# A transformer layer with attention and routed experts on one core: another beginning, the sinks' products at the end of attention, experts' weights split early

## The chip, the core and the metric

The kernel runs on one core of a Trainium2 chip. The core has a matrix engine (TensorE, PE in the profile), a vector engine (VectorE, DVE), a scalar engine (ScalarE, ACT), a general engine (GpSimd, POOL) and a queue engine that mostly starts transfers (SyncE, SP). They run their own instruction streams and wait for each other by semaphores. The metric is the device time of one launch in microseconds, lower is better.

## The reference, cut to what matters

x is 2048 tokens by 256. A vector c gives six rows (shift, scale and gate for each half of the layer).

```
mod = silu(c) @ wmod                       # sa, ca, ga, sb, cb, gb; gates pushed away from 0
h = layernorm(x) * (1 + ca) + sa
x = x + ga * attention(h)
h = layernorm(x) * (1 + cb) + sb
x = x + gb * experts(h)

# attention: 16 heads of 128, q and lk with rmsnorm and rope over half of the head
w  = softmax((h @ Wc + bc) in blocks of 16 tokens)   # the pooling weights
entries = sum over each block of w * h               # 128 compressed entries
ck, cv = rope(rmsnorm(entries @ Wk + bk)), entries @ Wv + bv
ctx_c = softmax(q.ck (causal), q.sink_k) @ (cv, sink_v)
ctx_l = softmax(q.lk over the last 128 tokens) @ (h @ Wlv + blv)
out = 0.5 * (ctx_c + ctx_l) @ Wo + bo

# experts: top 4 of 16, each 256 -> 176 -> 256 with silu, and one shared of 704 for all tokens
```

The sinks' share of the output is linear in the sinks' probabilities: it is the probabilities (17 columns, with one for the bias) times a small matrix, called sink_out, of 17 rows by 256: sink_v times Wo for each head, and the biases.

## The kernel before

Products that need more than one pass are made of split operands: a weight or an activation is copied to a rounded high part, and the rest is its low part, so that three fast products stand for one. ACT usually makes the high part, DVE the low part.

**The beginning** (lines 160 to 533 here) is a block of its own. PE makes the modulation rows (L341), DVE the layer norm's statistics (L445) and the centred x (L131), PE turns it (L137), ACT applies scale and shift (L302) and leaves hT, the normalised x with features on the partitions. PE multiplies hT by Wc spread over 128 columns (L358), so that every partition has all 2048 logits; DVE and POOL do softmax and the weighted sums on full width (L496 to L508). POOL makes the tables for the rotation (L409 to L412) and the first group's low weights (L424). The sinks' matrix comes from sink_v set on diagonals and the gated Wo, in four groups of four heads (L377, L484). Last come the compressed keys (L513 to L533). Then the block ends, and all engines meet.

**Attention** is a second block: 64 units, 4 groups of 4 heads by 16 tiles of 128 tokens, in a software pipeline of steps. In step u PE scores unit u, turns the probabilities of unit u-1, makes its context and output, and turns and projects units u+1 and u+2. Functions step, score, turn_probs, context, output, project for PE, and inverses, bias, low_parts, accumulate for DVE, are written out in the order in which they run. Ahead of the first step stand units 0 and 1: the projections (L658 to L660), bias (L882), rotation. The biases of all groups (bias_qk), the first weight chunk and the mask are asked for by SP when the block begins, since their place was used for other things in the beginning.

**The experts** are a third block. It ends the attention's residual with sink_prob times sink_out (L1269), normalises again, routes, computes the shared expert and then 79 tiles of 128 routed rows. Rows are read from memory by SP (load_xs, L1224), at most 8 tiles ahead: the load for tile t waits until the result of tile t-8 has been added in memory by POOL (add_rows, L1537). In turn i of the loop, PE turns tile i+2, makes gate and up of tile i+1 and turns the activation of tile i, then its down product of tile i-1. ACT takes h_high(i+2), silu(i+1), a_high(i); DVE h_low(i+2), act_mul(i+1), a_low(i), weigh_y(i-1). The 16 experts' weights are split to high and low parts in place: seven during the shared expert, nine (7 to 15) inside the loop, after turn t of ACT as the table late_at has it; the weights of 7, 8 and 9 are asked for at the loop's start, the others at a place in SP's row of loads that late_load gives. From tile 7 on PE waits until its tile's own expert is split, a number computed from a register (L1366).

## Time and profile before

| | us |
|---|---|
| median of 3 runs | 1320.95 (1316.76 to 1321.51) |
| the profiled execution | 1320.1 |
| its span, first to last instruction | 1318.2 |
| beginning, to the first score | 95.3 |
| attention, from there to the last output product | 825 |
| from there to the routed tiles | 168 |
| routed tiles | 195 |
| adding up and storing | 34 |

The span is the time between the first and the last recorded instruction; 1.9 us of the execution lie around it. PE is busy for 1176.3 us, DVE for 986.2, ACT for 889.4, POOL for 536.4. fp32 products of PE appear as two rows each in the trace.

### The profile page before, as it was taken

Reading aid. Unit: us, or ns where it says so; the run is one execution under the profiler, and the core shown is the slowest. Engines: PE = TensorE matmul, PEld = TensorE weight load, DVE = VectorE, ACT = ScalarE, POOL = GpSimd, SP = SyncE. Lnnn points to the kernel's source line nnn. Section 1 sums busy time; section 2 is a strip of 40 time slices with the busy share of each in tenths; the row PEclk is TensorE's granted clock in tenths of the full one; section 3 lists DMA queues with packets and bytes.
Section 4 is the critical chain, followed back from the end, with each engine's and each line's share of the span. In section 5 each row is a group of like instructions: output and inputs, shape, how many; then the busy total and the mean of one; then the engine's idle time right before and its main releaser. Section 6 shows DMA issues by size and latency. Waiting matters only on the chain. (4 is left out here: it accounts for less than half of the span.)

```text
span 1318.2 us, 24350 instructions
## 1 busy us (share of the span) xinstructions
PE 1176.3 (89%) x7447; PEld 1015.5 (77%) x7447; DVE 986.2 (75%) x2559; ACT 889.4 (67%) x3196; POOL 536.4 (41%) x426
## 2 busy tenths in 40 slices
PE   4469999999999999999999999997788978989990
PEld 2247888888888888888888888886467867778880
DVE  5857878888788887878888777784886556777773
ACT  1338898989989899998988888885322324444430
POOL 4523433343333333433334333331107764666661
PEclk7789999999999999999999999998689988999995
DMA  7035111111111111111100000000104537776768
GB/s 236 33 124 172 37 29 38 29 36 29 36 39 29 36 29 36 38 30 36 29 16 3 0 2 1 1 1 7 74 1 154 179 129 175 150 147 127 117 106 269
DMA packets 79454, 90.95 MB, mean 69 GB/s; under 512 B 14177, under 2 KB 73826, under 8 KB 78946
## 3 DMA queue, kind: packets, MB, share of 16 engines
q1 hardware_dynamic: 61650, 66.64, 16.7%
q0 software_dynamic: 14448, 19.31, 8.5%
q10 hardware_dynamic: 3232, 3.46, 0.8%
q8 instruction: 64, 1.05, 0.3%
q14 instruction: 60, 0.49, 0.1%
HBM read 65.89 MB, written 40.66 MB: 81 GB/s over the span
## 5 line engine op out<-in xcount | busy, mean ns | idle before, releaser
L800 ACT ACTIVATE prob<-psum,nmx,rstd_q 128x256 f32<-128x256 f32 (+16 forms) x512 | 242.7, 520 | 0.0
L1057 POOL TENSOR_TENSOR prob<-prob,inv 128x512 f32<-128x512 f32 x64 | 83.0, 1297 | 293.0 <-DVE inv L923 293.0
L658 PE MATMUL psum<-w_split,h_now 128*128 128x512 f32 x384 | 158.0, 411 | 8.4 <-DVE h_now L978 7.9
L1061 POOL TENSOR_TENSOR rstd<-ms_eps,half_const 128x4 f32<-128x4 f32 x64 | 88.5, 1382 | 181.4 <-DVE ms_eps L889 181.4
L1537 POOL DMA_INDIRECT acc<-y_out,xs_t x79 | 123.5, 1563 | 85.5 <-DVE y_out L1774 81.0
L780 ACT ACTIVATE squares<-qk_tok 128x128 f32<-128x128 f32 x512 | 152.1, 304 | 3.4 <-DVE qk_tok L882 3.1
L659 PE MATMUL psum<-w_split,h_now 128*128 128x512 f32 x384 | 152.2, 396 | 0.0
L660 PE MATMUL psum<-w_split,h_now 128*128 128x512 f32 x384 | 152.2, 396 | 0.0
L713 PEld LDWEIGHTS psum<-probT,v_ring 128*128 128x128 f32 x1024 | 119.7, 192 | 13.0 <-ACT probT L822 12.8
L713 PE MATMUL psum<-probT,v_ring 128*128 128x128 f32 x1024 | 127.1, 277 | 0.0
L800 ACT ACTIVATION_READ_ACCUMULATOR prob<-psum,nmx,rstd_q 128x1 f32 x512 | 122.0, 238 | 0.0
L658 PE MATMUL psum<-keys,qT 128*128 128x266 f32 (+15 forms) x256 | 108.6, 424 | 0.0
L698 PE MATMUL psum<-ident,prob 128*128 128x128 f32 (+7 forms) x768 | 106.0, 275 | 2.7 <-DVE prob L926 2.5
L780 ACT ACTIVATION_READ_ACCUMULATOR squares<-qk_tok 128x1 f32 x512 | 98.9, 193 | 0.0
L1530 POOL DMA_INDIRECT xs<-rows,idx x64 | 69.5, 1086 | 72.0 <-DVE idx L1675 52.8
L698 PEld LDWEIGHTS psum<-ident,prob 128*128 128x128 f32 (+7 forms) x768 | 89.9, 135 | 5.8 <-DVE prob L926 2.7
L658 PEld LDWEIGHTS psum<-w_split,h_now 128*128 128x128 f32 x384 | 72.5, 189 | 21.3 <-issue 6.7
L1069 POOL TENSOR_TENSOR rstd<-ms_eps,half_const 128x4 f32<-128x4 f32 x64 | 66.4, 1037 | 51.4 <-DVE ms_eps L891 51.4
L822 ACT COPY probT<-psum 128x512 f32<-128x512 f32 x128 | 68.8, 588 | 26.4 <-PE psum L698 26.2
L660 PEld LDWEIGHTS psum<-w_split,h_now 128*128 128x128 f32 x384 | 72.5, 189 | 17.6
L882 DVE TENSOR_TENSOR qk_tok<-psum,bias_qk 128x1024 f32<-128x1024 f32 x64 | 77.9, 1216 | 5.8 <-DMA bias_qk<-in_bias_qk 5.1
L682 PE MATMUL psum<-mask,ident_b 128*128 128x266 bf16 (+15 forms) x256 | 79.7, 311 | 2.7 <-ACT prob L800 2.7
(287 smaller groups left out, 3637.2 us busy)
## 6 DMA issues: line engine op xcount, KB each, us to landing
xs<-in_pads SPq DMA_DIRECT2D x45, 273.0 KB, 3.4
xs_t<-xs SPq DMA_DIRECT2D x79, 136.5 KB, 2.6
x_acc<-in_w_ex SPq DMA_DIRECT2D x9, 608.0 KB, 5.6
w_stage<-in_w_groups SPq DMA_DIRECT2D x48, 96.0 KB, 1.9
acc<-in_pads SPq DMA_DIRECT2D x2, 2176.0 KB, 13.8
stage<-in_w_ex SPq DMA_DIRECT2D x7, 608.0 KB, 4.5
sh_raw<-in_w_sh SPq DMA_DIRECT2D x1, 2304.0 KB, 9.0
x_acc<-in_x SPq DMA_DIRECT2D x2, 1024.0 KB, 14.5
```

The source lines that it names most:

```text
L658: t.matmul(out, lhs[1], rhs[0], start=start, stop=False)
L659: t.matmul(out, lhs[0], rhs[0], start=False, stop=False)
L660: last[0] = t.matmul(out, lhs[0], rhs[1], start=False, stop=stop)
L682: t.matmul(out, ident_b[:], mask[:, i, 0:n], start=True, stop=False)
L698: ins = t.transpose(psum[0:n, t_banks[c], h * P:(h + 1) * P], prob[:, h, lo:lo + n], ident[:])
L713: t.matmul(psum[:, V_BANK, h * P:(h + 1) * P], v_ring[:, c, h * HD:(h + 1) * HD], probT[:, c, h, :], start=False, stop=True, skip_group_ch ...
L780: ins = a.activation(squares[:, h, :], qk_tok[:, m, h, :], ACT.Square, accum_out=ms[:, m, h:h + 1])
L800: ins = a.activation(prob[:, h, lo:hi], psum[:, SC_BANK + h, lo:hi], ACT.Exp, bias=nmx[:, c, h:h + 1], scale=rstd_q[:, h:h + 1], accum_out ...
L882: v.tensor_tensor(qk_tok[:].rearrange("p m h d -> p (m h d)"), psum[:, 0:2, :].rearrange("p a b -> p (a b)"), bias_qk[:, group_of(u), :], ...
L1057: g.tensor_tensor(prob[:, heads, at], prob[:, heads, at], bc(inv[:, 0, heads], 2, 2 * P), ALU.mult).then_inc(s["prob_ready"], 1)
L1061: g.tensor_tensor(rstd[:, 0, :], ms_eps[:, 0, :], half_const[:, 0:HG], ALU.pow).then_inc(s["rstd_ready"], 1)
L1537: g.indirect_dma_start(acc[i % NACC][:], bass.IndirectOffsetOnAxis(ap=xs_t[:, i % NXS, ROW - 1:ROW].bitcast(U32), axis=0), y_out[:, i % NY ...
```

## The change

Beginning and attention are one block now. In the beginning

- x is first in SP's queue, and nearly all loads stand in one row ahead of the units;
- the centred x is kept for all 16 tiles (xhat), half of it made by ACT; the logits are made on DVE, one multiply-and-reduce per tile against Wc times scale, in two parts of 8 tiles; one small turn on PE brings them to 16 partitions, where the softmax is done;
- the entries are tiny products of xhat with block-diagonal weights on PE; the tables of the rotation are products of cosines and sines with diagonal matrices on PE;
- the first weights' high parts are made by POOL, the low parts by DVE, in three pieces, and unit 0's projections stand between the turns; unit 0's rotation and unit 1's projections stand ahead of the compressed keys' end;
- the sinks' matrix isn't made there. Wo is loaded again after the 48th unit's projections into the place of the weights of a group that is done, DVE sets sink_v on its diagonals in unit 60 (sink_values), and PE makes the 16 products behind the last output product of the loop (sink_shares).

In the routed stage the nine late experts are split after turns 0, 2, 3, 5, 6, 8, 9, 11 and 12 instead of 3, 9, 15 and so on to 51, and the tile i waits for min(i, 15) + 1 split experts, a constant.

```diff
-                    def logits(n):
-                        pe.wait_ge(wc_ready, 1)
-                        pe.wait_ge(hT_ready, n + 1)
-                        for k in range(KH):
-                            last = nc.tensor.matmul(psum[:, n, :], wc_rep[:, k, :], hT[:, k, n * TG:(n + 1) * TG],
-                                                    start=(k == 0), stop=(k == KH - 1))
-                        last.then_inc(logits_done, 1)
...
-                    def sink_share(g):
-                        pe.wait_ge(wo_ready, g + 1)
-                        for h in range(HG):
-                            last = nc.tensor.matmul(psum[:, 4, 0:HID], sv_bias[:, g * HG + h, :], wo_gated[:, wo_buf[g], h, :],
-                                                    start=(g == 0 and h == 0), stop=(g == NG - 1 and h == HG - 1))
-                        last.then_inc(wo_used, 1)
-                    sink_share(0)
-                    sink_share(1)
...
+                    load(x_acc[:, at, :], "x", x_in[half], d["x"].rearrange("(t p) n -> p t n", p=P)[:, at, :])
+                wmod = d["wmod"].rearrange("(k p) n -> p k n", p=P)
+                load(w_mod[:, 0, :, :], "wmod", wmod_in[0], wmod[:, :, 0:512])
+                load(trigT, "trigT", trig_in)
+                load(w_diag, "w_diag", trig_in)
+                load(ident[:], "ident", ident_in)
+                load(w_first, "w_first", wfirst_in)
+                load(wc_rep, "wc", wc_in, d["wc"].partition_broadcast(P))
+                load(b_c, "bc", wc_in, d["bc"].partition_broadcast(P))
+                load(bmask, "bmask", wc_in)
+                load(rows, "rows", kv_in, d["rows"].partition_broadcast(P))
+                load(bias_qk[:, 0, :], "bias_qk", s["bias_in"], d["bias_qk"][0].partition_broadcast(P))
+                for n in range(1, 3):
+                    load(w_mod[:, n, :, :], "wmod", wmod_in[n], wmod[:, :, n * 512:(n + 1) * 512])
+                load(w_kv[:, 0, :, :], "Wk", kv_in, d["Wk"].rearrange("(k p) n -> p k n", p=P))
+                load(w_kv[:, 1, :, :], "Wv", kv_in, d["Wv"].rearrange("(k p) n -> p k n", p=P))
+                load(trig_c, "trig_c", kv_in)
+                load(sink_kT, "sink_kT", sink_in)
+                load(ident_b[:], "ident_b", identb_in)
+                load(wo_first, "Wo", wo_in, d["Wo"][0:GW, :].rearrange("(h p) n -> p h n", p=P))
+                sp.wait_ge(bo_zeroed, 1)
+                load(sink_out[BIAS_ROW:BIAS_ROW + 1, :], "bo", sink_in)
+                load(mask[:], "mask", s["mask_in"])
+                chunk(0)
...
+                sp.wait_ge(s["v_projected"], NPRE)
+                sp.wait_ge(s["qk_biased"], NPRE)
+                for g in range(NG):
+                    load(wo_raw[:, g * HG:(g + 1) * HG, :], "Wo", s["sv_in"], d["Wo"][g * GW:(g + 1) * GW, :].rearrange("(h p) n -> p h n", p=P))
+                load(sink_vT, "sink_vT", s["sv_in"])
+                load(blvT, "blvT", s["sv_in"])
...
+                def sink_shares():
+                    pe.wait_ge(s["sv_set"], 1)
+                    for h in range(NH):
+                        ins = t.matmul(psum[:, K_BANK, 0:HID], sv_bias[:, h, :], wo_raw[:, h, :], start=(h == 0), stop=(h == NH - 1))
+                    ins.then_inc(s["sv_used"], 1)
...
+                def entries(tiles):
+                    n = C // NT
+                    for i in tiles:
+                        for k in range(KH):
+                            ins = t.matmul(psum[:, 5, k * C + i * n:k * C + (i + 1) * n], xhat[:, i, k * P:(k + 1) * P], wblk[:, i, :], start=True, stop=True)
+                    return ins
+                pe.wait_ge(c_spread, 1)
+                modulation(0, 0)
+                pe.wait_ge(trig_in, 32)
+                tables(0)
+                pe.wait_ge(ident_in, 16)
+                pe.wait_ge(mod_raw, 1)
+                for c in range(2):
+                    for k in range(KH):
+                        col = (c * KH + k) * (P // 2)
+                        ins = t.transpose(psum[0:P, 3, col:col + P // 2], mod_a[0:P // 2, c, k * P:(k + 1) * P], ident[0:P // 2, 0:P // 2])
+                ins.then_inc(mod_turned, 1)
+                turn(0)
+                tables(1)
+                turn(1)
+                project(0, (1,))
+                tables(2)
+                project(0, (0,))
+                turn(2)
+                project(0, (2,))
+                tables(3)
+                turn(3)
+                pe.wait_ge(lg_out, 1)
+                t.transpose(psum[0:NT, 3, 384:512], lg_s[:, 1, :], ident[:]).then_inc(lg_turned, 1)
+                pe.wait_ge(tables_ready, 4)
+                modulation(1, 6)
+                modulation(2, 7)
+                pe.wait_ge(wts_ready, 1)
+                t.transpose(psum[:, 3, 288:288 + NT], pool_b[0:NT, :], ident[0:NT, 0:NT]).then_inc(wts_turned, 1)
+                pe.wait_ge(blk_ready, 1)
+                pe.wait_ge(hT_ready, 4)
+                entries(range(NT // 2))
+                pe.wait_ge(mod_out, 2)
+                turn_qk(0)
+                entries(range(NT // 2, NT)).then_inc(ent_done, 1)
+                project(1, (1,))
+                pe.wait_ge(ent_ready, 1)
+                pe.wait_ge(kv_in, 64)
+                for m in range(2):
+                    for k in range(KH):
+                        ins = t.matmul(psum[:, 3, m * HD:(m + 1) * HD], entT[:, k, :], w_kv[:, m, k, :], start=(k == 0), stop=(k == KH - 1))
+                ins.then_inc(kv_done, 1)
+                pe.wait_ge(s["v_out"], 1)
+                project(1, (0, 2))
+                pe.wait_ge(ck_ready, 1)
+                t.transpose(psum[:, 3, 256:256 + C], ck[:, 1, :], ident[:]).then_inc(ck_turned, 1)
+                pe.wait_ge(keys_low, 1)
+                pe.wait_ge(identb_in, 16)
+                run_steps(step)
+                sink_shares()
+                turn_probs(NU - 1, t_order[:1], False)
+                pe.wait_ge(s["sink_sum"], 1)
+                turn_probs(NU - 1, t_order[1:], False)
+                context(NU - 1, False)
+                output(NU - 1, False)
...
+                def logits(tiles):
+                    for i in tiles:
+                        if i >= 2:
+                            dve.wait_ge(lg_summed, i - 1)
+                        v.tensor_tensor_reduce(lg_junk[:, i % 2, :], xhat[:, i, :], wc_mod, 1.0, 0.0, ALU.mult, ALU.add, lg_s[:, 0, i:i + 1]).then_inc(lg_summed, 1)
...
+                logits(range(NT // 2))
+                for n, m in enumerate((1, 0, 2)):
+                    dve.wait_ge(first_high, n + 1)
+                    at = slice(m * KH * GW, (m + 1) * KH * GW)
+                    v.tensor_tensor(w_split[:, 0, 1, at], w_first[:, at], w_split[:, 0, 0, at].bitcast(F32), ALU.subtract).then_inc(first_low, 1)
+                    if n == 0:
+                        low_h(0)
+                dve.wait_ge(xhat_ready, 2)
+                logits(range(NT // 2, NT))
+                dve.wait_ge(lg_summed, NT)
+                v.tensor_scalar(lg_s[:, 1, :], lg_s[:, 0, :], lg_c, b_c[:, 0:1], ALU.add, ALU.add).then_inc(lg_out, 1)
+                dve.wait_ge(s["bias_in"], 16)
+                bias(0)
...
+                def sink_values():
+                    dve.wait_ge(s["v_projected"], NPRE)
+                    v.memset(sv_bias, 0.0).then_inc(s["sv_zeroed"], 1)
+                    dve.wait_ge(s["sv_zeroed"], 1)
+                    dve.wait_ge(s["sv_in"], 16 * (NG + 2))
+                    v.tensor_copy(sv_bias[:, :, BIAS_ROW], blvT)
+                    v.tensor_copy(sv_bias.rearrange("p h t -> p (h t)")[:, 0:(NH - 1) * (P + 1) + 1:P + 1], sink_vT).then_inc(s["sv_set"], 1)
+                def sink_evac():
+                    dve.wait_ge(s["sv_used"], 1)
+                    v.scalar_tensor_tensor(sink_out[:], psum[:, K_BANK, 0:HID], 0.5, sink_out[:], ALU.mult, ALU.add).then_inc(s["sink_sum"], 1)
+                def sink_gate():
+                    dve.wait_ge(s["sink_sum"], 1)
+                    v.tensor_tensor(sink_out[:], sink_out[:], gates[:, 0, :], ALU.mult).then_inc(s["sink_sum"], 1)
...
+                low_weights(0)
+                run_steps(step)
+                sink_evac()
+                inverses(NU - 1)
+                keep_sink(NU - 1)
+                sink_gate()
+                low_probs(NU - 1)
+                low_ctx(NU - 1)
+                accumulate(NU - 1)
...
+                pool.wait_ge(wfirst_in, 16)
+                for m in (1, 0, 2):
+                    at = slice(m * KH * GW, (m + 1) * KH * GW)
+                    g.tensor_scalar(w_split[:, 0, 0, at], w_first[:, at], 1.0, 0.0, ALU.mult, ALU.add).then_inc(first_high, 1)
...
-            late_at = {6 * k + 3: NPREX - 1 + k for k in range(E - NPREX + 1)}
-            late_load = {6 * k + NXS + 4: NPREX + 2 + k for k in range(E - NPREX - 2)}
+            late_at = {3 * (k // 2) + 2 * (k % 2): NPREX - 1 + k for k in range(E - NPREX + 1)}
+            late_load = {t + NXS + 1: e + 3 for t, e in late_at.items() if e + 3 < E}
...
-                        pe.wait_ge(f["ex_low"], i + 1 if i < NPREX - 1 else e_at[i] + 1)
+                        pe.wait_ge(f["ex_low"], min(i, E - 1) + 1)
```

What the DVE does at the end of attention. Before, the last unit's inverses come straight behind the sum of the unit ahead (inv are the inverse sums, sink_prob the sinks' probabilities):

```order
L990 TENSOR_TENSOR x_acc<-x_acc,psum 128x256 [waits out_done]
L923 RECIPROCAL inv<-sums 128x8 [waits exps_done]
L926 TENSOR_TENSOR prob<-prob,inv 128x4x128 [waits inv_ready]
L931 TENSOR_TENSOR sink_prob<-prob,inv 128x4 [waits inv_ready]
L968 TENSOR_TENSOR probT_ent<-psum,probT_ent 128x512 [waits p_ready]
```

and now the sum over the sinks' products stands between them:

```order
L887 TENSOR_TENSOR x_acc<-x_acc,psum 128x256 [waits out_done]
L938 SCALAR_TENSOR_TENSOR sink_out<-psum,sink_out 128x256 [waits sv_used]
L820 RECIPROCAL inv<-sums 128x8 [waits exps_done]
L823 TENSOR_TENSOR prob<-prob,inv 128x4x128 [waits inv_ready]
L828 TENSOR_TENSOR sink_prob<-prob,inv 128x4 [waits inv_ready]
L943 TENSOR_TENSOR sink_out<-sink_out,gates 128x256 [waits sink_sum]
```

What moved: L938, with its wait for PE's products, stands ahead of the last unit's inverses on DVE.

What SP does in the routed stage (xs_t are the tiles' rows, x_acc the place of a late expert's raw weights). Before, after the first eight rows and three experts:

```order
L1224 DMA xs_t<-xs 128x273 x5
L1214 DMA x_acc<-in_w_ex 128x1216
L1224 DMA xs_t<-xs 128x273 x6
L1214 DMA x_acc<-in_w_ex 128x1216
L1224 DMA xs_t<-xs 128x273 x6
L1214 DMA x_acc<-in_w_ex 128x1216
```

and now:

```order
L1263 DMA xs_t<-xs 128x273 x2
L1253 DMA x_acc<-in_w_ex 128x1216
L1263 DMA xs_t<-xs 128x273 x2
L1253 DMA x_acc<-in_w_ex 128x1216
L1263 DMA xs_t<-xs 128x273
L1253 DMA x_acc<-in_w_ex 128x1216
L1263 DMA xs_t<-xs 128x273 x2
L1253 DMA x_acc<-in_w_ex 128x1216
L1263 DMA xs_t<-xs 128x273
L1253 DMA x_acc<-in_w_ex 128x1216
L1263 DMA xs_t<-xs 128x273 x2
L1253 DMA x_acc<-in_w_ex 128x1216
```

What moved: experts 10 to 15 stand behind the row loads of tiles 9, 11, 12, 14, 15 and 17, which wait for the adds of tiles 1, 3, 4, 6, 7 and 9; before they stood behind tiles 12, 18, 24 and on.

## Rows read from the trace of the kernel before

**Rows 1.** The page: TensorE's granted clock in 40 slices of the span, in tenths.

```profile
PEclk7789999999999999999999999998689988999995
```

**Rows 2.** Stages: us from:to, length, busy us (instructions) by engine, PE clock, DMA share, GB/s.

```profile
0.00:70.70 70.70, 30.46 (x93) 18.43 (x94) 51.94 (x79) 17.34 (x21) 34.83 (x23) 0.72 0.40 125
70.70:95.30 24.60, 16.18 (x62) 12.31 (x62) 11.18 (x34) 7.03 (x32) 4.00 (x4) 0.84 0.40 158
95.30:908.50 813.20, 803.27 (x5354) 704.20 (x5353) 648.99 (x1598) 724.73 (x2814) 299.34 (x252) 1.00 0.11 30
1089.00:1284.00 195.00, 179.68 (x1176) 160.25 (x1176) 143.81 (x568) 85.06 (x246) 118.63 (x76) 0.97 0.72 137
...
```

**Rows 3.** The same view, of three shorter stretches.

```profile
25.00:30.00 5.00, 2.58 (x11) 2.21 (x12) 5.00 (x9) 1.45 (x2) 5.00 (x4) 0.50 0.87 263
...
1090.00:1096.00 6.00, 4.68 (x16) 3.86 (x17) 1.83 (x10) 1.43 (x4) 0.00 (x0) 0.51 0.87 265
...
1235.00:1280.00 45.00, 43.93 (x297) 39.40 (x296) 32.79 (x138) 19.37 (x60) 30.87 (x20) 1.00 0.72 118
```

**Rows 4.** Timeline of the beginning: start us, us, engine, line, operation, count.

```profile
20.97 2.70 DVE L445 BATCH_NORM_STATS2 stats<-x_acc 128x6 f32<-128x256 f32 x8
...
24.72 4.58 DVE L131 TENSOR_SCALAR work<-x_acc,ln_mean,ln_rstd 128x256 f32<-128x256 f32 x8
...
36.56 1.64 DVE L466 SCALAR_TENSOR_TENSOR gates<-gate_tmp,gates 128x512 f32<-128x512 f32 x1
38.23 2.67 DVE L131 TENSOR_SCALAR work<-x_acc,ln_mean,ln_rstd 128x256 f32<-128x256 f32 x8
...
49.19 3.62 PE L377 MATMUL psum<-wo_gated,bias_qk 128*128 128x256 f32 x16
...
60.59 7.63 POOL L424 TENSOR_TENSOR w_split<-w_mod,w_split 128x3072 fp32r<-128x3072 f32 x1
```

**Rows 5.** Timeline from the compressed keys' bias to the first score.

```profile
70.72 0.28 DVE L513 TENSOR_TENSOR ck<-psum,rows 128x128 f32<-128x128 f32 x1
...
76.77 0.90 DVE L1030 TENSOR_TENSOR keys<-ckT,keys 128x128 fp32r<-128x128 f32 x4 [0.37 <-ACT keys L864]
...
82.79 1.22 DVE L882 TENSOR_TENSOR qk_tok<-psum,bias_qk 128x1024 f32<-128x1024 f32 x1 [5.12 <-DMA bias_qk<-in_bias_qk]
...
95.29 0.29 PE L682 MATMUL psum<-mask,ident_b 128*128 128x266 bf16 x1
```

**Rows 6.** Timeline of the last unit of attention.

```profile
909.98 0.20 DVE L923 RECIPROCAL inv<-sums 128x8 f32<-128x8 f32 x1 [1.01 <-ACT prob L800]
...
910.96 0.66 PE L698 MATMUL psum<-ident,prob 128*128 128x128 f32 x4 [2.46 <-DVE prob L926]
```

**Rows 7.** Transfers by tile: issuer, operation, count, KB of each, us from issue to landing.

```profile
bias_qk<-in_bias_qk SPq DMA_DIRECT2D x1, 2048.0 KB, 7.1
```

**Rows 8.** Tile x_acc from 1090 to 1230: durations in ns, min/median/max; landings in us.

```profile
L1470 ACT CAST w_ex<-x_acc x9: 1208/1211/1214, 1103.4 to 1223.4; 128x1216 fp32r<-128x1216 f32 x9
...
L1706 DVE TENSOR_TENSOR w_ex<-x_acc,w_ex x9: 1157/1158/1159, 1107.0 to 1227.1; 128x960 fp32r<-128x960 f32 x9
...
DMA to landing us min/median/max: 4.3/5.6/8.1
```

**Rows 9.** Timeline of POOL and SP in the routed stage: adds of tiles 0, 2, 3, 12, 78.

```profile
1100.35 1.61 POOL L1537 DMA_INDIRECT acc<-y_out,xs_t  x1 [19.55 <-DVE y_out L1774]
...
1104.68 1.56 POOL L1537 DMA_INDIRECT acc<-y_out,xs_t  x1 [0.71 <-DVE y_out L1774]
1106.80 1.61 POOL L1537 DMA_INDIRECT acc<-y_out,xs_t  x1 [0.57 <-DVE y_out L1774]
...
1129.59 1.56 POOL L1537 DMA_INDIRECT acc<-y_out,xs_t  x1 [0.65 <-DVE y_out L1774]
...
1286.37 1.55 POOL L1537 DMA_INDIRECT acc<-y_out,xs_t  x1 [0.30 <-DVE y_out L1774]
...
1104.32 0.33 SPq L1224 DMA_DIRECT2D xs_t<-xs  x1
```

1514 lines of the change are left out of this document (718 added, 796 removed).

## The prediction

> **What bounds the kernel now.** I read the page first, then a table of the stages, then the timelines of the two stages that the change rewrites. The page's row of PE's clock is full nearly everywhere; it falls in the first slices, between attention and experts, and at the end, where PE stands still [rows 1]. The stage table says why [rows 2]: up to 70.7 us PE works 30.46 and the busiest engine is DVE with 51.94; from there to the first score at 95.3 nobody is busy for more than 16 of 24.6; then come 813.2 us in which PE works 803.27; among the routed experts (1089 to 1284) it works 179.68 of 195. So attention is PE's, and the change leaves its loop alone. What can move is the beginning, the last unit of attention, and the routed stage, where PE has 15 us to lose or win.
>
> **The beginning.** It ends where PE starts the first score, at 95.29 [rows 5]. I follow the new order to the same instruction.
>
> Up to the compressed keys' projection, whose bias DVE adds at 70.72 [rows 5]. In the new order DVE is again the longest line, so I sum DVE, with waits where another engine is later:
> - x is first in the queue. A load of 2048 KB into an idle queue lands after 7.1 us [rows 7], so x's halves are there by about 5.7 and 8.5. Two groups of statistics at 2.70 us, each with some 1.0 of small steps (the gap from 23.67 to 24.72) [rows 4], from 5.7 on: 13.0.
> - Centring 8 tiles: 2.67 us where POOL rests, 4.58 where it works [rows 4]. POOL works for part of it: 3.7, at 16.7.
> - 8 logits of 128x256 by multiply and reduce, which the trace hasn't at this size. Lower bound: the 0.33 of one centring of that size; upper bound: the 1.64 of a gate step of twice the size beside a busy POOL [rows 4]. I take 0.55, near the lower one, whose size it has. With the products that prepare Wc: 6.8, at 23.5.
> - Three low parts of the first weights, 128x1024, at 1.22 (the bias, same size [rows 5]) to 1.6, and one of 256: 4.8, at 28.3. They need POOL's high parts: POOL took 7.63 for a subtraction of all 3072 columns [rows 4], so its third piece is ready near 25 if the weights landed at 17.5.
> - Eight more logits, their sum, the first bias: 5.8, at 34.1. PE is then later: table products, unit 0's projections and four groups of turns end near 36, and ACT's copies behind them release DVE at 37.7. This wait of 3.6 is my least sure term.
> - Softmax on 16 partitions, rotation, mean squares, with two trips to ACT and PE: 7.6, at 45.3. The gates (4 steps of 128x512, 0.7 to 1.64), the first Wo, low keys and queries: 8.7, at 54.
> - PE has meanwhile made the modulation's rest, 32 tiny entry products and a third of unit 1's projection: the compressed projection is ready at about 55.3, against 70.7.
>
> From there to the first score. Before, 24.6 us: 6.95 to finish the compressed keys (70.72 to 77.67), then DVE waits for the 2048 KB of biases, asked for only when the block begins [rows 5, 7], then unit 0's rotation and unit 1's projection run alone. In the new order all that is done before; the 6.95 are left: first score at 62.2. What is late next is unit 1's bias, begun 1.2 us ahead of the first score before, and behind it now: 1.5. The beginning gives 95.3 - 62.2 - 1.5 = 31.6. Bounds: the second half alone is 17.6 less the 1.5, and 5 more is the least for a DVE that has lost its full-width softmax; at the most DVE's line shrinks by 7 (logits at 0.35, no wait for PE): 21 to 39.
>
> Where POOL works without a break (5.00 of 5 us from 25 to 30 [rows 3]), DVE's centring goes at 0.57 a piece instead of 0.33, but both go on. The Trainium skill ("SBUF — State Buffer", the table of terms) says more: the two arbitrate for one port pair, and the loser fully blocks. By that rule the first logits would stand behind POOL's three high parts, up to 7.6 us, which makes 1310. The rows show stretching, not a full stop, so I keep my sum.
>
> **The sink products** leave the beginning (inside the above) and come behind the last scores: 16 of 128x256. Eight took 3.62 on PE [rows 4], so 7.24. PE is free from 908.5, and before waited 2.46 for DVE's product [rows 6]. DVE now stands at the sinks' sum ahead of the last inverses: 908.5 + 7.24 + 0.5 = 916.2, against 909.98 when the inverses began. Queued behind that wait are the last normalising, on ACT and POOL, and all of PE's last unit. Loss 6.3; not under 4.5 (PE kept busy may keep its clock), not over 8. Clearing the sinks' matrix on DVE in unit 60 is 2048 columns, some 2.2 us, in a step where DVE works 649 of 813 [rows 2]: 0.2, and 2 if no gap lies there.
>
> **The routed stage.** Two things change.
>
> The register. From the seventh tile on PE computed what to wait for. Ahead of that two adds lie 2.12 apart (1104.68, 1106.80) [rows 9]; in the last quiet stretch 20 tiles take 45 us, 2.25 each [rows 3]. PE has no other gap there, so I price a tile at 2.13 from now on; if the register isn't the cause, it stays at 2.25.
>
> The splits. One costs ACT 1.21 and DVE 1.16 and a small piece [rows 8], before and after; but all nine now stand in 13 tiles, and the loads of experts 10 to 15 stand on SP behind row loads that wait for an add eight tiles back. Call S(i) the time of POOL's add for tile i; S(0) = 1100.35, and SP's next row load went out 3.97 behind it [rows 9]. A weight load is 0.4 more to issue and 5.6 to land [rows 8]: it is there at S(j) + 10.0. ACT wants it in turn i at S(i-1) - 1.3; if it has to wait until A, the next add comes at A + 3.85 (split, high and low part, product, weighing).
> - Expert 7, turn 0, lands near 1099.0: S(0) = 1102.9. Experts 8 and 9, turns 2 and 3, cost 1.1 each, since DVE has 1.7 of its own in 2.13: S(1) = 1104.6, S(3) = 1110.2, S(4) = 1113.5.
> - Expert 10, turn 5, behind S(1): 1114.6, S(5) = 1118.5. Expert 11, turn 6, behind S(3): 1120.2, S(6) = 1124.1. Expert 12: no wait.
> - Expert 13, turn 9, behind S(6): 1134.1, S(9) = 1138.0. Expert 14: no wait.
> - Expert 15, turn 12, behind S(9): 1148.0, S(12) = 1151.9.
>
> Before, S(12) was 1129.59: 22.3 later. From there to the last add, 1286.37 [rows 9], the kernel before took 156.8 for 66 tiles; 66 at 2.13 are 140.6: 16.2 given back. PE stands still twice for some 5 us and may fall to its lower clock, as it ran from 1090 to 1096 [rows 3]: 1 more. Net 7 lost. Bounds: no wait at all, 10 won; tiles at 2.25 and loads of 8.1, 18 lost.
>
> The nine weight loads take 4.3 to 8.1 us, median 5.6 [rows 8]. The Trainium skill ("DMA: Bandwidth & Descriptors", Anatomy of one DMA) prices one at about 2.0 us fixed plus its bytes at 436 GB/s; an estimate from that page is 3.4. By that rule each wait shrinks by 2.2 and the sum is about 1295. Rows and adds share the wires here, so I keep the row.
>
> **Sum**, against the profiled execution's 1320.1: 1320.1 - 31.6 + 6.3 + 0.2 + 7 = 1302.0. The median of the runs shown is 1320.95, 0.1% above, less than I can place.
>
> **Rivals.**
> - B, the routed stage wins. If every load comes in time, S(12) is 1100.35 + 12 x 2.13 + 9 x 1.1 = 1135.8, 6.2 late, against 16.2 given back: 10 won, 1285. For it: a load landed in 4.3. Against it: the order on SP.
> - C, the beginning gives only 20: POOL stretches DVE's line, and the lower clock PE's [rows 1]. The rest as forecast: 1314.
> - D, slower. The six late loads run one behind the other, each behind an add that needed the one before: 4.0 + 0.4 + 8.1 + 3.85 = 16.4 a load, 98 for six, where the seven tiles up to S(12) took some 17 before. 81 later and 16 given back are 65 lost, and the time is 1360. It decides once the stage loses over 32. For it: expert 13 hangs on 11, and 15 on 13. Against it: 10, 12 and 14 hang on adds long past.
> - E, the beginning doesn't start as it says: the first score waits for something I gave no time, the mask or the first weight chunk, last of some 9 MB in SP's queue. At the 288 GB/s of the 2048 KB load that is 32 us, far ahead of 62. If it still came at 78: 1318.
>
> **Chances.** Forecast 0.45, B 0.22, C 0.18, E 0.09, D 0.06. A measurement of this kernel tells 0.5% (6.6 us) from no change. Faster by more: the forecast, B and nearly all of C: 0.84; within: the rest of C and most of E: 0.09; slower: D and a sliver of E: 0.07. The range holds B and C and leaves out E and D: 1284 to 1316.
>
> **What would show it.** The compressed bias on DVE near 55 and the first score near 62; below 50 or above 70 my line of DVE is wrong. At the end of attention, 16 products without a break and some 8 us between the last output product and the next turn. In the routed stage, ACT waiting for a weight load four times, 2 to 7 us each, and tiles 2.13 apart behind the fifteenth. The forecast is wrong altogether if attention's 813 us change or no such waits show.

## The result and the profile after

The changed kernel takes 1311.99 us (median of 10 runs, 1306.34 to 1316.02), the one before 1319.36 beside it (1314.84 to 1321.51). The ratio is 0.9946, 95% interval 0.9931 to 0.9962: faster, by 7.4 us where I forecast 18. The time is inside my range of 1284 to 1316, but the gain is less than half of the forecast. The profiled execution spans 1308.8 us, the one before 1318.2.

The page's row of TensorE's clock, against [rows 1]:

```profile
PEclk8789999999999999999999999998899978899995
```

Stages of the changed kernel, columns as in [rows 2]: to the first score, the first step, the other steps up to the last score, and the routed tiles.

```profile
0.00:67.50 67.50, 47.77 (x201) 38.03 (x201) 39.14 (x128) 25.43 (x64) 15.01 (x17) 0.82 0.42 144
67.50:82.80 15.30, 9.31 (x42) 7.66 (x42) 9.49 (x24) 9.51 (x42) 4.13 (x4) 0.78 0.66 185
82.80:873.50 790.70, 785.40 (x5255) 689.89 (x5254) 637.65 (x1571) 709.66 (x2758) 293.62 (x248) 1.00 0.11 32
1068.00:1279.00 211.00, 182.29 (x1185) 166.69 (x1185) 145.52 (x571) 85.52 (x246) 122.90 (x79) 0.94 0.69 127
```

Up to the first score PE is now busier (47.77) than DVE (39.14): the bound of the beginning has gone over from DVE to PE. The long middle is untouched. The routed stage has nearly the same PE work as before (182.3 us for 179.7) in a window 16 us longer, at a granted clock of 0.94 where it was 0.97.

The beginning, timelines of PE, DVE and ACT, to be read against [rows 4, 5]. The matrix engine's L528 are the entry products; x32 counts instructions, two for each product.

```profile
43.75 4.96 PE L528 MATMUL psum<-wblk,xhat 128*128 128x8 f32 x32 [0.64 <-DVE wblk L1018]
48.56 1.95 PE L408 MATMUL psum<-ident,qk_rot 128*128 128x128 f32 x8
50.30 6.83 PE L528 MATMUL psum<-wblk,xhat 128*128 128x8 f32 x32
...
59.69 1.91 PE L570 MATMUL psum<-w_kv,entT 128*128 128x128 f32 x8
...
67.46 0.29 PE L424 MATMUL psum<-mask,ident_b 128*128 128x266 bf16 x1 [2.22 <-DVE keys L1058]
...
75.58 1.97 PE L408 MATMUL psum<-ident,qk_rot 128*128 128x128 f32 x8 [5.99 <-POOL qk_rot L1088]
...
82.84 0.29 PE L424 MATMUL psum<-mask,ident_b 128*128 128x274 bf16 x1
```

```profile
52.11 1.23 DVE L1036 TENSOR_TENSOR w_out<-wo_first,w_out 128x1024 fp32r<-128x1024 f32 x1 [0.21 <-ACT w_out L749]
61.64 0.29 DVE L1038 TENSOR_TENSOR ck<-psum,rows 128x128 f32<-128x128 f32 x1 [8.30 <-PE psum L570]
...
68.12 1.22 DVE L779 TENSOR_TENSOR qk_tok<-psum,bias_qk 128x1024 f32<-128x1024 f32 x1
70.51 0.36 DVE L845 TENSOR_TENSOR w_split<-w_stage,w_split 128x192 fp32r<-128x192 f32 x1 [1.17 <-ACT w_split L594]
```

```profile
70.13 0.35 ACT L594 CAST w_split<-w_stage 128x192 fp32r<-128x192 f32 x1 [2.22 <-DMA w_stage<-in_w_groups]
```

DVE is through at 53.3 (forecast 54) and then waits 8.30 us for PE, which spends 11.8 us (4.96 and 6.83) on the 32 tiny entry products, 64 instructions. The compressed bias comes at 61.64 and the first score at 67.46. Then the first step takes 15.4 us (10.9 before, 95.29 to 106.20). In it ACT waits 2.22 us for the second weight chunk, DVE 1.17 for ACT's copy of it, and PE stands 5.99 before it can turn unit 1.

The end of attention, against [rows 6]:

```profile
883.26 7.07 PE L494 MATMUL psum<-wo_raw,sv_bias 128*128 128x256 f32 x32
...
891.68 0.66 PE L440 MATMUL psum<-ident,prob 128*128 128x128 f32 x4 [1.35 <-DVE prob L823]
```

The routed stage, against [rows 8, 9]: ACT's casts of experts 10, 11, 13 and 15, PE's first tile and its two longest waits for an expert's low part, and POOL's adds of tiles 0, 12, 13 and 78. (A slip of mine: 1286.37 in [rows 9] is the add of tile 77; the last, tile 78, went out at 1288.23. So the kernel before took 158.6 us and not 156.8 from add 12 to the last.)

```profile
1091.72 1.20 ACT L1509 CAST w_ex<-x_acc 128x1216 fp32r<-128x1216 f32 x1 [3.19 <-DMA x_acc<-in_w_ex]
1099.14 1.20 ACT L1509 CAST w_ex<-x_acc 128x1216 fp32r<-128x1216 f32 x1 [5.46 <-DMA x_acc<-in_w_ex]
...
1111.91 1.20 ACT L1509 CAST w_ex<-x_acc 128x1216 fp32r<-128x1216 f32 x1 [3.91 <-DMA x_acc<-in_w_ex]
...
1124.33 1.20 ACT L1509 CAST w_ex<-x_acc 128x1216 fp32r<-128x1216 f32 x1 [4.84 <-DMA x_acc<-in_w_ex]
```

```profile
1067.88 1.50 PE L1391 MATMUL psum<-ident,xs_t 128*128 128x128 f32 x4 [8.46 <-DMA xs_t<-xs]
...
1122.20 0.42 PE L1221 MATMUL psum<-w_ex,hs 128*128 x1 [2.30 <-DVE w_ex L1745]
...
1129.21 0.66 PE L1221 MATMUL psum<-w_ex,hs 128*128 x1 [4.75 <-DVE w_ex L1745]
```

```profile
1080.24 2.34 POOL L1576 DMA_INDIRECT acc<-y_out,xs_t  x1 [21.22 <-DVE y_out L1813]
...
1127.72 1.61 POOL L1576 DMA_INDIRECT acc<-y_out,xs_t  x1 [5.41 <-DVE y_out L1813]
1133.63 1.56 POOL L1576 DMA_INDIRECT acc<-y_out,xs_t  x1 [4.30 <-DVE y_out L1813]
...
1278.70 1.56 POOL L1576 DMA_INDIRECT acc<-y_out,xs_t  x1 [0.30 <-issue]
```

The ledger, changed kernel against the one before, from the two profiled executions (us). The first row names the times of the first score; "feed-forward part" is the block of the experts from its first product on (L1301, L1262 before).

| place | forecast | measured |
|---|---|---|
| first score (95.29 to 67.46) | -33.1 | -27.8 |
| first step longer | +1.5 | +4.5 |
| unit 60's step | +0.2 | +0.5 |
| last score to the feed-forward part (23.9 to 26.7) | +6.3 | +2.8 |
| from there to the first tile | 0 | -2.2 |
| first tile to last add | +7 | +13.4 |
| sum | -18.1 | -8.8 |

The spans differ by 9.4; the 0.6 that are left lie in the steps between and behind the last add.

### The profile page after: what moved, and what is told of

Its sections match the earlier page's. It is cut to its first block and busy times, and to the rows that moved or that the text cites. A ratio compares the mean times of both kernels' runs of the same rounds, so it can differ in the third digit from the quotient of the medians.

```text
span 1308.8 us, 24464 instructions
## 1 busy us (share of the span) xinstructions
PE 1179.3 (90%) x7525; PEld 1029.3 (79%) x7525; DVE 966.2 (74%) x2582; ACT 890.6 (68%) x3209; POOL 513.1 (39%) x416
## 5 line engine op out<-in xcount | busy, mean ns | idle before, releaser
L401 PE MATMUL psum<-w_split,h_now 128*128 128x512 f32 x384 | 153.4, 400 | 0.0
L402 PEld LDWEIGHTS psum<-w_split,h_now 128*128 128x128 f32 x384 | 73.2, 191 | 17.3
L400 PEld LDWEIGHTS psum<-w_split,h_now 128*128 128x128 f32 x384 | 73.7, 192 | 16.0 <-DVE h_now L875 4.1
L401 PEld LDWEIGHTS psum<-w_split,h_now 128*128 128x128 f32 x384 | 74.3, 193 | 12.1
```

Of the source, the lines that this page charges most:

```text
L400: t.matmul(out, lhs[1], rhs[0], start=start, stop=False)
L401: t.matmul(out, lhs[0], rhs[0], start=False, stop=False)
L402: last[0] = t.matmul(out, lhs[0], rhs[1], start=False, stop=stop)
```

## The experiments

Each is an edit of the changed kernel, shown shortened; "adds 0 to 13" is the time between POOL's adds of these tiles (31.6 us before, 53.4 after). Ratios are to the kernel before, run beside each (1318 to 1319 us).

### The routed stage

**r_old_table**

```diff
-late_at = {3 * (k // 2) + 2 * (k % 2): NPREX - 1 + k for k in range(E - NPREX + 1)}
+late_at = {6 * k + 3: NPREX - 1 + k for k in range(E - NPREX + 1)}
-pe.wait_ge(f["ex_low"], min(i, E - 1) + 1)
+pe.wait_ge(f["ex_low"], i + 1 if i < NPREX - 1 else e_at[i] + 1)
```
(and late_load as before)

> The changed kernel with the routed stage of the kernel before: its two tables of splits and loads, and the wait computed in a register. In the changed kernel's trace the adds of tiles 0 and 13 lie 53.4 us apart (31.6 before), those of tiles 13 and 78 145.1 (156.3 before). Theory 1, the split table is what the stage lost: 0 to 13 back at 31.6, 13 to 78 back at 156.3, expert 7 no longer waited for in turn 0, so the span falls from 1308.8 by 10.6 to 13 and the median from 1312.0 to about 1300. Theory 2, the loss comes from what stands ahead of the stage (another place of the scattered rows and the clock there), not from the table: 0 to 13 stays over 45 us and the time within 4 us of the changed kernel's.

Measured: 1299.66 us, ratio 0.9868 (0.9846 to 0.9889); adds 0 to 13 in 30.75. Theory 1: the two tables and the constant wait together cost 12 us. Without them the change comes in at 1300.

**r_register**

```diff
-pe.wait_ge(f["ex_low"], min(i, E - 1) + 1)
+pe.wait_ge(f["ex_low"], i + 1 if i < NPREX - 1 else e_at[i] + 1)
```

> The changed kernel with one line as before: from tile 7 on TensorE waits for the expert that the tile really uses, computed in a register; the tables of splits and loads stay new. It asks two things. What the register costs: my prediction had 0.12 us a tile (2.25 to 2.13), 8 us in all over 72 tiles, so 1320.0 by that; the changed kernel's own rows (2.15 to 2.19 in quiet stretches against 2.25) say 0.06 to 0.10, 4 to 7 us. Rival: nothing, the time of a tile is set elsewhere, and it stays at 1312. Where the stage stands still: if ScalarE, in order behind its wait for a weight load, is what stops the tiles, adds 0 to 13 stay about 53 us apart; if it is TensorE's constant wait for experts that the tile doesn't use, they fall below 45 and the kernel is faster than the changed one.

Measured: 1311.53 us, ratio 0.9948 (0.9928 to 0.9969): the changed kernel's time. Adds 0 to 13 take 49.9, with ACT's four waits still there (3.2, 4.7, 4.9, 3.3): ACT in order is what stops the tiles. The add of tile 13 follows 3.1 behind that of tile 12 and not 5.9. From add 13 to 78, 147.9 against 145.1: 0.04 us a tile, where I had 0.12.

**r_early_load**

```diff
-late_load = {t + NXS + 1: e + 3 ...}
+late_load = {t + NXS: e + 3 ...}
 for t in range(NXS, NTILE):
-    load_xs(t)
     if t in late_load: ...
+    load_xs(t)
```

> The changed kernel with the loads of experts 10 to 15 asked for earlier in SP's order: right behind the split that frees their place and ahead of the row load eight tiles on, some 5 us sooner each; nothing else moves. Theory 1, the order on SP makes ScalarE's waits (3.2, 5.5, 3.9, 4.8 us for experts 10, 11, 13, 15): experts 10 and 11 come within 1 us of when they are wanted, adds 0 to 13 fall from 53.4 to about 40 us, and the kernel is 10 to 15 us faster than the changed one, 1297 to 1302. Theory 2, the loads are slow for lack of bandwidth beside row loads and adds (5.8 us each, whenever asked): the waits shrink by less than a third, under 5 us in all.

Measured: 1298.42 us, ratio 0.9852 (0.9832 to 0.9872); adds 0 to 13 in 42.7. ACT's waits for experts 10, 11, 13 and 15 are 0, 0.4, 0.8 and 0.7 us. Theory 1: the loads' place on SP makes ACT's waits. What is left is PE's, for low parts of experts that the tile doesn't use:

```profile
1114.92 0.42 PE L1221 MATMUL psum<-w_ex,hs 128*128 x1 [2.29 <-DVE w_ex L1745]
...
1119.62 0.66 PE L1221 MATMUL psum<-w_ex,hs 128*128 x1 [1.86 <-DVE w_ex L1745]
```

**r_early_reg**: both edits, earlier loads and the register's wait.

> The changed kernel with the earlier loads of experts 10 to 15 (1298.4 us measured, adds 0 to 13 in 42.7 us) and the wait computed in a register as before. With the earlier loads two stands of TensorE on the constant wait are left, 2.3 and 1.9 us before tiles 14 and 15, both for a split on VectorE of an expert that the tile doesn't use. Theory 1, the constant wait costs there and saves nothing per tile (the register alone measured 1311.5 against 1312.0): adds 0 to 13 fall by 3 to 5 us to 38 to 40, the rest of the stage stays within 3 us, and the time is 1294 to 1297. Theory 2, the register costs 0.12 us a tile as I predicted: 3 to 5 won and 8 lost, 1301 to 1303.

Measured: 1296.61 us, ratio 0.9826 (0.9807 to 0.9844). Adds 0 and 13 of this kernel:

```profile
1077.16 2.34 POOL L1576 DMA_INDIRECT acc<-y_out,xs_t  x1 [20.58 <-DVE y_out L1813]
...
1113.65 1.56 POOL L1576 DMA_INDIRECT acc<-y_out,xs_t  x1 [1.53 <-DVE y_out L1813]
```

36.5 us, 6.2 less than with the constant wait, and PE stands nowhere over 1 us for an expert's low part. The rest of the stage is 4.0 longer (151.2 against 147.2). So the profiles leave 2.2 us won, and the medians 1.8, with intervals that overlap a little: the constant wait costs what theory 1 says in this place, but in all the two waits can hardly be told apart.

**r_ahead** has the register's wait again and the splits six turns apart, as r_old_table has them, but expert 7 is loaded early and split ahead of the tiles, so that only eight are left for them. Expert 10 is asked for ahead of the tiles, and three row loads go out before the last store:

```diff
 store_acc(2)
+load_expert(7)            # when stores 0 and 1 have landed
+sp.wait_ge(f["scattered"], 16 * NT * TOPK)
+for t in range(3): load_xs(t)
 store_acc(3)
```

> The changed kernel with the routed stage's wait and spacing of splits as before (which alone measured 1299.7), and three things more: expert 7 is loaded as soon as the first two of four stores of x_acc have landed and split ahead of the first tile, while ScalarE and VectorE have nothing to do; the first three row loads go out when the rows are scattered and no longer behind the last store; expert 10 is asked for ahead of the tiles. Theory 1: the first tile's turn, 8.5 us behind the end of the shared expert in the changed kernel, comes 3 to 4 us earlier, and one split of 1.1 us is out of the tiles: 1294 to 1296. Theory 2: the rows' transfers are late whatever their place on SP (they wait for the scattered rows): 1 us for the split, 1298 to 1300.

Measured: 1292.91 us, ratio 0.9810 (0.9783 to 0.9838), 6.8 under r_old_table where I expected 4 to 5.

```profile
1056.06 1.20 ACT L1515 CAST w_ex<-x_acc 128x1216 fp32r<-128x1216 f32 x1
```

```profile
1064.14 1.39 PE L1397 MATMUL psum<-ident,xs_t 128*128 128x128 f32 x4 [5.09 <-DMA xs_t<-xs]
```

Expert 7's cast stands at 1056.06, in ACT's idle time, and PE waits 5.1 us for the rows, where it waited 8.4 in r_old_table. From the feed-forward part's start to the first add it takes 174.2 us against r_old_table's 177.2 (180.1 in the changed kernel), which is the 3 to 4 of theory 1. The other 4.0 are between the first and the last add (185.2 against 189.2). The split that is gone explains 1.1 of them, and one profile of each doesn't show the rest.

### The beginning

**b_ent_half**

```diff
-entries(range(NT // 2, NT)).then_inc(ent_done, 1)
+entries(range(NT // 2, NT // 2 + 1)).then_inc(ent_done, 1)
```

> The changed kernel with 7 of the 16 tiles' entry products left out (14 of 32 products of 128x8; their compressed entries stay undefined, so the output is not the reference's). In the changed kernel's trace VectorE has finished its work before the compressed keys at 53.3 us and then waits 8.3 us for TensorE, which spends 4.96 + 6.83 us on the 32 entry products. Theory 1, TensorE sets this part: the bias of the compressed keys comes 6.0 us earlier, at 55.7, near the 55.3 of my prediction, and the first score at 61.5; the time falls by 4 to 6 us, to 1306 to 1308, if the first steps keep it. Theory 2, the small products only fill time in which something else is late (ScalarE's copies, the weights of the compressed projection in the queue): under 2 us earlier.

Measured: 1302.88 us (4 runs), ratio 0.9877 (0.9850 to 0.9904): 9.1 less than the changed kernel, where I expected 4 to 6. PE's second piece, and DVE's compressed bias:

```profile
47.77 0.76 PE L528 MATMUL psum<-wblk,xhat 128*128 128x8 f32 x4
```

```profile
52.65 0.29 DVE L1038 TENSOR_TENSOR ck<-psum,rows 128x128 f32<-128x128 f32 x1 [0.35 <-PE psum L570]
```

The first score comes at 58.15, 9.3 earlier, more than the 6.0 that I left out: this execution also ran the first half of the entries at the full clock (3.74 us, not 4.96). r_early_reg, whose beginning is the changed kernel's to the letter, did so too and scores first at 63.6:

```profile
42.72 3.74 PE L528 MATMUL psum<-wblk,xhat 128*128 128x8 f32 x32 [0.64 <-DVE wblk L1018]
```

Against that execution it is 5.5, for 6.0 expected. Theory 1: PE sets this part. The products explain 5.5 of the 9.1 us; the rest of the gain isn't explained.

**b_chunk**

```diff
+split_weights(0)           # ACT: ahead of the entries' copies
 act.wait_ge(ent_done, 1)
...
 act.wait_ge(pre_done, 1)
-split_weights(0)
...
-if nxt:                     # DVE, in the step
+if nxt and u:
     bias(u + 1)
...
+low_weights(0)             # DVE: right behind Wo's low part
 dve.wait_ge(kv_done, 1)
...
+bias(1)
 dve.wait_ge(s["keys_set"], HG)
...
-low_weights(0)
 run_steps(step)
```

> The changed kernel with three things in the beginning moved: the split of the first weight chunk on ScalarE and VectorE goes ahead of the compressed keys, so that the second chunk is asked for near 54 us and not at 68; and unit 1's bias on VectorE goes ahead of the wait for the compressed keys' copies, in which VectorE stands 1.8 us. My prediction priced unit 1's late bias at 1.5 us and had no term for the second chunk. Theory 1: the first step, 15.4 us in the changed kernel against 10.9 before, loses ScalarE's wait of 2.2 us and VectorE's of 1.2 and gets 2.5 to 4 us shorter, with the first score where it was (67.5): 1308 to 1310. Theory 2: the first step is long because nothing overlaps in a pipeline's first step, and the waits only move: under 1 us, 1311 to 1312.

Measured: 1305.70 us, ratio 0.9914 (0.9891 to 0.9937): 6.3 less, where I expected 2 to 4. PE's first two steps in r_early_reg, with the order unchanged, then in this kernel:

```profile
63.61 0.29 PE L424 MATMUL psum<-mask,ident_b 128*128 128x266 bf16 x1 [2.22 <-DVE keys L1058]
...
79.61 0.29 PE L424 MATMUL psum<-mask,ident_b 128*128 128x274 bf16 x1
```

```profile
63.42 0.29 PE L424 MATMUL psum<-mask,ident_b 128*128 128x266 bf16 x1 [2.21 <-DVE keys L1060]
68.98 1.09 PE L408 MATMUL psum<-ident,qk_rot 128*128 128x128 f32 x8 [2.13 <-POOL qk_rot L1089]
...
74.45 0.28 PE L424 MATMUL psum<-mask,ident_b 128*128 128x274 bf16 x1 [0.16 <-ACT prob L627]
```

The first step takes 11.0 us, 4.4 less than in the changed kernel: theory 1. But not all of it lasts. Units 2 and 3 come later behind it, and from the first score to unit 3's it takes 39.0 us against 41.6, so 2.6 are kept. The first score itself came 4.0 earlier (63.42 for 67.46) in an execution that drew the higher clock; best, with the same beginning, scores first at 66.91. So 1305.7 may hold some luck with the clock.

The edit moves two things, the chunk and the bias. best_kv (below) has the early chunk and leaves the bias in the step, with b_kv_first's order: its first step takes 12.4 us, b_kv_first's with the late chunk 14.8. So the chunk is worth some 2.4, and the bias the 1.3 or so between 12.4 and 11.0.

**b_kv_first**

```diff
 kv products
+project(1, (1,))           # stood ahead of them
+turn of the compressed keys
 project(1, (0, 2))
```

> The changed kernel with TensorE's order in the beginning changed: the products of the compressed keys go ahead of the first third of unit 1's projection, and the turn of the compressed keys ahead of the other two thirds. Theory 1, TensorE's line sets the compressed keys: their bias comes 2.7 us earlier (58.9 instead of 61.6 with TensorE at its lower clock), but the projection then fills TensorE up to 65.8, so the first score comes only 1.7 earlier, 1310 to 1311. Theory 2: what is won is lost again in the first step, which needs unit 1's bias: 1312.

Measured: 1307.92 us, ratio 0.9922 (0.9900 to 0.9944): 4.1 less, where I expected 1 to 2. But the first score at 63.47 has the higher clock in it (entries' first half in 3.74), and its first step is 14.8: the order's own gain can't be told from the clock's by one profile.

### The sinks' products

**s_none**

```diff
-sink_shares()
-pe.wait_ge(s["sink_sum"], 1)
-sink_evac()
-sink_gate()
```

> The changed kernel without the 16 sinks' products at the end of attention, their sum on VectorE and its gate; it leaves the learned sinks' values and the output bias of attention out of the result in this way. Theory 1, my prediction's term: the products stand between the last output product and the next turn, 8.4 us in the changed kernel's trace, of which 2.5 would be spent waiting for VectorE anyway: 6.0 us less from there to the feed-forward part. Part of that may be given back, since TensorE would stand idle for 2.5 us and its clock may fall as it did before (0.86 in that stretch): then 2.9 to 4.5 less. Rival: no gain at all (within 1 us), since the end of attention is set by VectorE's and ScalarE's chain. Time 1306 to 1309 by theory 1, 1312 by the rival.

Measured: 1304.76 us, ratio 0.9905 (0.9884 to 0.9925), 7.2 less. From the last score to the feed-forward part: 23.4 us without the products, 26.6 to 28.3 in the nine kernels of this study that have all 16 in this place. So 3.2 to 4.8 of the 7.2 are seen there, under the 6.0 of theory 1 and close to the 2.9 to 4.5 that I gave if the clock fell. It did fall: the granted clock is 0.85 over these 23.4 us, and 1.00 in the changed kernel's 26.7 (0.94 in r_register's 28.3). Where the rest of the 7.2 comes from the profile doesn't show.

**s_halves**

```diff
 step(62): ... output(61)
+sink_shares(0)             # 8 products into bank Q; summed behind inverses(62)
 after step(63):
-sink_shares()              # 16 products
+sink_shares(1)             # 8 products; summed behind inverses(63)
```

> The changed kernel with the 16 sinks' products in two halves of 8, each in a place where TensorE stands 2.5 us anyway: the first behind the last output product of step 62 (it stands 2.5 us there for the exponentials), the second where all 16 stand now; and the sum on VectorE behind the last inverses and no longer ahead of them. Theory 1, the products cost what is longer than the stand that they fill: 3.5 - 2.5 = 1.0 in each place, 2 in all, where they cost 6.0 now; from the last unit's score to the feed-forward part 26.7 to 28.2 us fall to 22 to 24, the last score comes 1 later, and the time is 1308 to 1309. Theory 2, with sinks' products TensorE keeps its clock, so that their net price is 3 to 4 only: then this wins 1 to 2, 1310 to 1311.

Measured: 1305.96 us, ratio 0.9910 (0.9889 to 0.9932).

```profile
870.63 3.61 PE L499 MATMUL psum<-wo_raw,sv_bias 128*128 128x256 f32 x16
...
883.86 3.61 PE L499 MATMUL psum<-wo_raw,sv_bias 128*128 128x256 f32 x16
...
895.53 1.91 PE L1310 MATMUL psum<-ident,sink_prob 128*17 128x128 f32 x16 [0.79 <-PEq L298]
```

The last score comes at 874.08, and 21.45 us later the feed-forward part begins, at a granted clock of 1.00: the products hide in PE's stands. Theory 1, and the gain of 6.0 is nearly twice the 3 to 4 that I expected. Counted from unit 62's score, so that the first eight products are inside, it takes 32.1 us, against 36.6 in the changed kernel and 33.4 in s_none. That is 1.2 less than with no products at all (one profile of each). The clock is what speaks for s_halves there, 1.00 against 0.85: in these two profiles filling the stands won back more than the products cost. The edit also moves DVE's sum behind the last inverses; what that alone gives wasn't run.

### The three together

**best** is b_chunk, s_halves and r_ahead.

> The edits of three runs together: the first weight chunk split early and unit 1's bias ahead of the compressed keys' copies (1305.7 alone), the sinks' products in two halves (1306.0 alone), and the routed stage of the run submitted beside this one (expected 1295). If the three places are independent, the gains add: 1312.0 - 6.3 - 6.0 - 17 = 1282.7; of the 6.3 some 3 came from TensorE's higher clock in the beginning of that run's profile, which the edit doesn't cause, so 1283 to 1286. If they share a cause (the clock given back at one place and lost at the next), less: 1290.

Measured: 1291.52 us (1282.78 to 1295.91), ratio 0.9796 (0.9772 to 0.9821): outside the 1283 to 1286 of independent gains, and near the 1290 of the other case.

**best_kv** is the same with b_kv_first's order.

> The same three together with TensorE's order of the run on the compressed keys' products, and unit 1's bias back in the first step, since its products now end last. If the order wins 1.7 us and the bias costs 1.2 again, this is within 1 us of the run before it; if VectorE's bias in the first step was the larger part of what the early chunk won, 2 to 3 us slower.

Measured: 1288.69 us (1278.97 to 1290.28), ratio 0.9760 (0.9731 to 0.9789): 30 us under the kernel before, 23 under the changed one, and the lowest median of the study, though its interval overlaps best's. Yet the gains don't add. Over r_ahead (1292.9) I expected 12 and the medians give 1.4 and 4.2. In best's profile the feed-forward part begins 7.8 earlier than in r_ahead's and the span is 9.3 shorter (1280.9); in best_kv's it begins 9.8 earlier, but the span is only 1.7 shorter, and the tiles took 193.6 us from first to last add where r_ahead's took 185.2. So the early stages keep their gain, and the routed stage varies by 8 us between executions with the same code. The 8 us lie behind add 13: from there to the last it takes 161.8 us in best_kv and 153.4 in best. best_kv's trace shows where PE stood for a tile's rows:

```profile
1102.08 0.65 PE L1406 MATMUL psum<-ident,xs_t 128*128 128x128 f32 x2 [2.09 <-DMA xs_t<-xs]
```

In the 6 us from 1098 on the granted clock is 0.85, and the next add comes 6.2 us behind the one before it. The same happens near 1176, where PE waits 1.2 us for rows, the clock is 0.72 and an add comes 5.8 behind. In best no wait of PE for rows is over 0.8 us in this stretch, and the clock is 1.00 all through. So late rows, and a lower clock behind them, are part of it. Why rows come late in one execution and not in the other is open. best's profile is also the fastest of its six runs, so that its 1280.9 isn't typical.

## Why the prediction was right or wrong

**The beginning: the step "PE has meanwhile made the modulation's rest, 32 tiny entry products ..." failed.** I summed DVE's line (its end was right: 53.3 for 54) and gave PE's no sum: the entry products were priced at nothing. An entry product has 8 columns, but its other operand is a whole 128x128 piece of xhat, loaded anew each time, and each is done in two instructions. The view of line L528 in the changed kernel, its weight loads with min/median/max in ns:

```profile
L528 PEld LDWEIGHTS psum<-wblk,xhat x64: 186/333/339, 43.7 to 56.7; 128*128 128x128 f32 x64
```

The 32 products took 11.8 us. That is 213 ns an instruction at the lower clock (6.83 us for 32 at a granted clock of 0.50) and 117 ns at the full one (3.74 for 32 in r_early_reg, at 1.00). The compressed bias came at 61.64 and not at 55.3, and the first score 5.3 us later than forecast. b_ent_half shows the mechanism.

The Trainium skill ("TensorE: Matmul & The Clock Gate", LDWEIGHTS) has a load's time go by the stationary operand's columns; an estimate from its formula is 128/1.2 = 107 ns. The 117 ns that the trace has for a load and its product at the full clock are near that, and the 213 ns at the lower clock are twice it.

**The first step: "What is late next is unit 1's bias ...: 1.5" left out a term; 4.5 were lost.** The second weight chunk is asked for only when the first is split, and that now stands behind the compressed keys. In the kernel before ACT waited for this chunk too, 2.48 us, but the wait ended at 95.28, with the first score; now it ends 2.7 us behind it. b_chunk and best_kv show the parts: the chunk some 2.4, the bias some 1.3, near its 1.5; together that is 3.7 of the 4.5. The two misses of the beginning are the 8 us by which it fell short (31.6 forecast, 23.4 measured). Rival C (20 gained) came close in number alone: it had POOL stretch DVE's line, which ended on time; what was late was PE's.

**The sinks' products: right in mechanism, the net smaller.** The turn came 8.4 us behind the last output product (said: some 8), 6.0 more than before. But from the last score to the feed-forward part the granted clock was 1.00, where the kernel before has 0.86, and 3.2 came back. s_none, without the products, has 0.85 again, so that it is the products that keep PE's clock. How much comes back varies: the changed kernel's profile shares its 26.7 us with two others, and in the other six with all 16 products this part takes 28.0 to 28.3, which leaves a net loss of 4.1 to 4.4. s_halves shows that nearly the whole cost was avoidable.

**The routed stage: the waits were right, the give-back was not.** ACT waited for experts 7, 10, 11, 13 and 15 as worked out, and adds 0 to 12 took 47.5 us (forecast 49.0). r_early_load shows the cause, the place on SP. What failed is the step "I price a tile at 2.13 from now on": add 12 to the last gave back 7.7 and not 15.2 (17.0, had I read the last add rightly). The 2.13 rested on one interval between two adds. (One slip more: S(1) = 1104.6 lies 1.7 behind S(0), where a tile is 2.13.) From add 13 on it was 11.2 (156.3 before, 145.1 after): 7.7 would be the seven splits that this part is rid of, at the 1.1 each of the forecast, and the 3.5 left are 0.05 us a tile; r_register says 0.04 for the register. The other 3.5 were lost between adds 12 and 13, where I had given the constant wait no price: PE stood 4.75 us ahead of tile 15 for expert 15's low part, which that tile doesn't use. r_register and r_early_reg, without that wait, have 3.1 us between these adds.

**Rivals.** B (every load in time, 10 won) didn't happen. r_early_reg comes nearest to its condition, with no wait of ACT for a load over 1.3 us, and shows that B's sum was wrong too. Adds 0 to 12 took 33.4 us, where B has 35.5; but add 12 to the last took 154.4, only 4.3 less than before and not 16.2. D fell: expert 12 had no wait, and expert 14 one of 0.16 us. E fell: from 38 to 50 us the core's DMA engines moved nothing, so mask and first chunk had landed long before.

**POOL beside DVE, and the weight loads.** POOL's three high parts stood beside DVE's first two products of 128x256:

```profile
18.60 3.23 POOL L1113 TENSOR_SCALAR w_split<-w_first 128x1024 fp32r<-128x1024 f32 x3 [2.73 <-DMA w_first<-in_w_first]
```

```profile
19.84 1.09 DVE L985 TENSOR_TENSOR wc_mod<-mod_a,wc_rep 128x256 f32<-128x256 f32 x1 [2.19 <-DMA bmask<-in_bmask]
20.85 1.25 DVE L986 CUSTOM_DVE_ANT_0 lg_junk<-mod_a,wc_rep 128x256 f32<-128x256 f32 x1
```

They took 1.09 and 1.25 us where the logits of the same size, behind POOL's work, take 0.42, and POOL's pieces 1.08 each. By the Trainium skill's rule ("SBUF — State Buffer", table of terms) the loser blocks fully; the rows can't tell a stop inside DVE's instruction from a slower one. POOL's three pieces took 3.23 us in all, not the up to 7.6 that I had reckoned with, and ended at 21.8, ahead of the first logit at 22.14. So the case in which the rule would have cost time didn't arise. The nine weight loads landed after 5.8 us in the median, again above the 3.4 that I had estimated from the Trainium skill ("DMA: Bandwidth & Descriptors", Anatomy of one DMA). That section gives its fit for transfers issued by GpSimd, and these come from SP's queue, so my estimate stretched it.

## What to carry to other kernels

When a change shortens the longest engine's line, sum the second engine's line over the same window, and price small products by the operand that must be loaded for each and not by their few columns. A load's place in its queue decides when it lands: ask what frees its buffer, and put it right behind that. A wait that needs more than the tile uses has a price too, even where it saves an instruction. And work can be nearly free in a place where its engine would stand.

## What the hardware showed

The same instructions of the beginning ran at two paces. In seven of the eight profiles with the changed kernel's beginning the first score came at 67.2 to 68.1 us, in one (r_early_reg) at 63.6. From 38 to 50 us the granted clock was 0.88 there, and 0.77 to 0.86 in the others. The window of the changed kernel, then of r_early_reg:

```profile
38.00:50.00 12.00, 11.24 (x58) 8.60 (x57) 8.62 (x19) 7.43 (x29) 3.58 (x3) 0.83 0.00 0
```

```profile
38.00:50.00 12.00, 11.23 (x63) 8.86 (x63) 9.63 (x24) 8.33 (x31) 3.58 (x3) 0.88 0.00 1
```

Nothing in the code differs up to that point. Over all 13 profiles with the new beginning the first half of the entries took 3.74 us in four (r_early_reg, b_ent_half, b_chunk, b_kv_first) and 4.87 to 5.82 in the other nine. So an effect of 4 us in the beginning needs more than one profile, and I have marked where one alone decides nothing.

The clock also fell while PE ran without a gap. In the changed kernel the granted clock was 1.00 from 34 to 46 us. From 44 us on PE was busy all the time, with entry products, and from 46 us it was granted 0.50. It kept that through the second half of them and came back to 1.00 only behind them, near 63 us, while PE made products of 128x512. In r_early_reg the fall came at 47 us and the return at 57, in the same order. What brings it down there wasn't tested.
